# The second experts in pairs on TensorE's row halves, one tile at a time

## The diff under test

The last stage is rewritten. The weights `w1_1` of experts 2q and 2q + 1 now lie on rows 0 to 63 and 64 to 127, x is turned with its 64 features on both row halves (`xr` holds each row twice), and `up` issues the two experts of a pair one after the other, each on its 64 rows and into its own bank. The router does the same with two tiles. `down` now makes all 8 experts of one tile in one bank, begun by a product that puts b2 there: `b2_3` holds b2 as three bfloat16 rows whose sum is b2, made by `split_b2` on VectorE at the beginning of the first experts' stage. VectorE then multiplies the bank (8 x 64 columns) by the tile's shares in one operation and sums over the experts and h in a second (`multiply`, `total`); ScalarE puts h beside the products (`put_h`). The choice of the next chunk's experts is spread between these. At the beginning of the stage `spin` lets TensorE multiply ones into a bank that nobody reads. In the diff, removed lines of the last stage are left out (they are in the listing above).

```diff
--- before.py
+++ after.py
@@ -140,7 +140,6 @@
             for t in (S.w1c[D:128, 0:D], S.w1p[0:P, D:128], S.w1p[P:2 * P, :], S.w1p[2 * P:128, :], S.sg_w1[D:128, :], S.wx[D:128, :], S.ppT[P:2 * P, :],
                       S.ppT[2 * P:128, :], S.pcsT[D:128, :], S.w2c[0:D, ST:GT], S.w2c[D:128, 0:ST]):
                 st.done(V.memset(t, 0.0))
-            st.done(V.memset(S.w1_1[D:128, :, :], 0.0))
             st.done(V.memset(S.ones_bf[:, :], 1.0))
             st.done(V.memset(S.eps[:, :], EPS))
             st.done(V.memset(S.half_pi[:, :], HALF_PI))
@@ -287,10 +286,12 @@
              (S.wr0[:, :], A["wr0"]), (S.br0[:, :], A["br0"].partition_broadcast(128)),
              (L.wq[:, :, :], A["wq"].rearrange("h d e -> d h e")), (L.wk[:, :, :], A["wk"].rearrange("h d e -> d h e")),
              (L.wo[:, :, :], A["wo"].rearrange("o (h e) -> o h e", e=D)),
-             (S.gamma[:, :], col(A["gamma"])), (S.beta[:, :], col(A["beta"])), (S.wr1[:, :], A["wr1"]),
+             (S.gamma[0:D, :], col(A["gamma"])), (S.gamma[D:128, :], col(A["gamma"])), (S.beta[0:D, :], col(A["beta"])),
+             (S.beta[D:128, :], col(A["beta"])), (S.wr1[0:D, :], A["wr1"]), (S.wr1[D:128, :], A["wr1"]),
              (S.br1[:, :], A["br1"].partition_broadcast(128)),
-             (S.w1_1[0:D, :, :], A["w1_1"].rearrange("e d h -> d e h")), (S.w2_1[:, :, :], A["w2_1"].rearrange("e h d -> h e d")),
-             (S.b1_1[:, :], A["b1_1"].rearrange("e h -> h e")), (S.b2_1[:, :], A["b2_1"])]
+             (S.w1_1[0:D, :, :], A["w1_1"].rearrange("(q a) d h -> a d q h", a=2)[0]),
+             (S.w1_1[D:128, :, :], A["w1_1"].rearrange("(q a) d h -> a d q h", a=2)[1]), (S.w2_1[:, :, :], A["w2_1"].rearrange("e h d -> h e d")),
+             (S.b1_1[:, :], A["b1_1"].rearrange("e h -> h e")), (S.b2_row[:, :], A["b2_1"].rearrange("e d -> (e d)").partition_broadcast(3))]
     return L, pairs
 
 
@@ -1387,6 +1388,8 @@
         w2e = sb("w2e", [HID, 2, CH, D])
         hidT = sb("hidT", [HID, 2, CH, 128])
         ys = sb("ys", [128, 2, CH, D])
+        b2_part = sb("b2_part", [3, 3, E1 * D], BF16)
+        b2_rest = sb("b2_rest", [3, 2, E1 * D])
 
         loaded = [sem(f"slots_loaded{r}") for r in range(2)]
         stored = [sem(f"slots_stored{r}") for r in range(2)]
@@ -1399,6 +1402,7 @@
         relued = sem("relued")
         y_ready = sem("y_ready")
         y_copied = sem("y_copied")
+        split = Steps(S, sem("b2_split_steps"))
 
         rows_in = A["slot_x"].rearrange("(g k p) d -> g p k d", k=CH, p=128)
         rows_out = A["slot_y"].rearrange("(g k p) d -> g p k d", k=CH, p=128)
@@ -1491,6 +1495,21 @@
         def _(dve):
             V = nc.vector
 
+            def split_b2(eng):
+
+                split.start(eng)
+                do = split.do
+                do(V.tensor_copy(b2_part[:, 0, :], S.b2_row[:, :]))
+                do(V.tensor_tensor(b2_rest[:, 0, :], S.b2_row[:, :], b2_part[:, 0, :], ALU.subtract))
+                do(V.tensor_copy(b2_part[:, 1, :], b2_rest[:, 0, :]))
+                do(V.tensor_tensor(b2_rest[:, 1, :], b2_rest[:, 0, :], b2_part[:, 1, :], ALU.subtract))
+                do(V.tensor_copy(b2_part[:, 2, :], b2_rest[:, 1, :]))
+                do(V.tensor_scalar(b2_rest[:, 0, :], b2_part[:, 0, :], S.ident[0:3, 0:1], None, ALU.mult))
+                for k in (1, 2):
+                    do(V.scalar_tensor_tensor(b2_rest[:, 0, :], b2_part[:, k, :], S.ident[0:3, k:k + 1], b2_rest[:, 0, :],
+                                              ALU.mult, ALU.add))
+                do(V.tensor_copy(S.b2_3[:, :], b2_rest[:, 0, :]))
+
             def copy_w2(experts, r):
                 for k in range(CH):
                     V.tensor_copy(w2e[:, r, k, :], S.w2_0[:, bass.ds(experts[r * CH + k], 1), :].rearrange("p a d -> p (a d)")
@@ -1512,6 +1531,7 @@
             V.memset(xsT[D:128, :, :], 0.0).then_inc(padded, 1)
             dve.wait_ge(padded, 2)
             V.memset(xsT[D:D + 1, :, :], 1.0).then_inc(padded, 1)
+            split_b2(dve)
             dve.wait_ge(S.experts_in, 64)
             experts = owners(dve, 0, 2 * CH)
             for r in range(2):
@@ -1877,217 +1897,246 @@
 
 def second_experts_stage(nc, S, A, out):
 
...
+    NP2 = E1 // 2
     with ExitStack() as ctx:
         sb = lambda n, s, d=F32: ctx.enter_context(nc.sbuf_tensor(n, s, d))
         sem = lambda n: ctx.enter_context(nc.semaphore(n))
         r2 = sb("r2", [128, B])
...
+        xr = sb("x4", [128, 2, CH, 2, D])
         xT = sb("x4T", [128, 2, W])
         logits = sb("logits1", [128, CH, E1])
         top = sb("top1", [128, CH, 8])
         top_i = sb("top_i1", [128, CH, 8], U32)
         top_f = sb("top_f1", [128, CH, 2])
...
+        gap = sb("gap1", [128, CH])
         hot = sb("hot1", [128, 2, CH, E1])
         share = sb("share", [128, 2, CH, E1])
...
+        hid = sb("hid1", [HID, 2, E1, W])
+        parts = sb("parts", [128, 2, CH, D, E1 + 1])
         acc = sb("acc", [128, 2, CH, D])
 
...
         scaled = sem("r2_rooted")
+        x_made = sem("x4_made")
         turned = sem("x4_turned")
         x_copied = sem("x4T_copied")
         scored = sem("router1_scored")
...
+        logits_read = sem("logits1_read")
+        differed = sem("tops_differed")
+        tanhed = sem("gap_tanhed")
         hidden = sem("hidden1")
         gelued = sem("gelued1")
         y_ready = sem("y1_ready")
+        weighed = sem("y1_weighed")
+        summed = sem("y1_summed")
+        h_put = sem("h_put")
         sent = [sem(f"sent{r}") for r in range(2)]
...
+        dve_st = Steps(S, sem("experts1_dve_steps"))
 
         block = ctx.enter_context(nc.Block())
+
+        up_bank = lambda p, a: S.ps[2 * (p % 2) + a]
+        y_bank = lambda k: S.ps[4 + k % 2]
+        x_bank = S.ps[6]
+        score_bank = [S.ps[7], S.ps[6]]
 
         @block.vector
         def _(dve):
             V = nc.vector
+            st = dve_st
+            st.start(dve)
 
             def normed(c, r, reused):
...
                 if reused:
                     dve.wait_ge(turned, c - 1)
...
+                for k in range(CH):
+                    t = c * CH + k
+                    last = V.tensor_scalar(xr[:, r, k, :, :], bc(S.h[:, t, :].unsqueeze(1), [128, 2, D]), S.mean[:, t:t + 1],
+                                           r2[:, t:t + 1], ALU.subtract, ALU.mult)
+                last.then_inc(x_made, 1)
+
+            def logit(c):
                 dve.wait_ge(scored, c + 1)
...
+                for a in range(2):
+                    V.tensor_tensor(logits[:, :, :].rearrange("p (k a) e -> p a k e", a=2)[:, a],
+                                    score_bank[a][:, 0:2 * E1].rearrange("p (k e) -> p k e", e=E1),
+                                    bc(S.br1[:, :].unsqueeze(1), [128, 2, E1]), ALU.add).then_inc(logits_read, 1)
+
+            def best():
                 for k in range(CH):
                     st.done(V.max(top[:, k, :], logits[:, k, :]))
...
+
+            def where():
                 for k in range(CH):
                     st.done(V.max_index(top_i[:, k, :], top[:, k, :], logits[:, k, :]))
...
+                V.tensor_tensor(gap[:, :], top[:, :, 1], top[:, :, 0], ALU.subtract).then_inc(differed, 1)
+
+            def mark_best():
+                st.done(V.tensor_copy(top_f[:, :, :], top_i[:, :, 0:2]))
+
+            def mark_hot():
                 for j in range(2):
                     st.done(V.tensor_tensor(hot[:, j, :, :], bc(S.iota_free[:, 0:E1].unsqueeze(1), [128, CH, E1]),
                                             bc(top_f[:, :, j:j + 1], [128, CH, E1]), ALU.is_equal))
...
+
+            def spread():
+                st.done(V.tensor_tensor(hot[:, 1, :, :], hot[:, 1, :, :], hot[:, 0, :, :], ALU.subtract))
+
+            def gate(c):
                 dve.wait_ge(tanhed, c + 1)
...
+                st.done(V.tensor_scalar(gap[:, :], gap[:, :], 0.5, 0.5, ALU.mult, ALU.add))
+
+            def weigh():
+                st.done(V.tensor_tensor(hot[:, 1, :, :], hot[:, 1, :, :], bc(gap[:, :].unsqueeze(2), [128, CH, E1]), ALU.mult))
+
+            def shares(r):
+                st.done(V.tensor_tensor(share[:, r, :, :], hot[:, 0, :, :], hot[:, 1, :, :], ALU.add))
+
+            def multiply(c, r, k):
+                dve.wait_ge(y_ready, c * CH + k + 1)
+                V.tensor_tensor(parts[:, r, k, :, 0:E1].rearrange("p d e -> p e d"), y_bank(k).rearrange("p (e d) -> p e d", d=D),
+                                bc(share[:, r, k, :].unsqueeze(2), [128, E1, D]), ALU.mult).then_inc(weighed, 1)
+
+            def total(c, r, k):
+                if k == 0:
+                    dve.wait_ge(h_put, c + 1)
+                    if c >= 2:
+                        dve.wait_ge(sent[r], 16 * (c // 2))
+                dve.wait_ge(weighed, c * CH + k + 1)
+                V.reduce_sum(acc[:, r, k, :], parts[:, r, k, :, :], AX.X).then_inc(summed, 1)
+
+            def chunk(c, r, after, second):
+                multiply(c, r, 0)
```

(243 more changed lines are left out.)

72 lines of the change are left out of this document (removed).

## The program it belongs to

```python
mu = jnp.mean(x, axis=-1, keepdims=True)
var = jnp.mean(jnp.square(x - mu), axis=-1, keepdims=True)
xn = (x - mu) * jax.lax.rsqrt(var + EPS) * gamma + beta
logits = jnp.einsum('bsd,de->bse', xn, Wr) + br
top_vals, top_idx = jax.lax.top_k(logits, K)              # K = 2 of E = 8
w = jax.nn.softmax(top_vals, axis=-1)
w_full = jnp.einsum('bsk,bske->bse', w, jax.nn.one_hot(top_idx, E, dtype=w.dtype))
y = jnp.zeros(x.shape[:-1] + (DOUT,), x.dtype)
for e in range(E):                                        # D = 64, H = 128, DOUT = 64
    h = jax.nn.gelu(jnp.einsum('bsd,dh->bsh', xn, W1[e]) + b1[e], approximate=False)
    y_e = jnp.einsum('bsh,hd->bsd', h, W2[e]) + b2[e]
    y = y + y_e * w_full[..., e, None]
return h_in + y
```

## The kernel as it stood

| what | us |
|---|---|
| time, median of 3 | 887.86 |
| the profiled execution's own time | 888.22 |
| its span in the trace | 885.2 |
| TensorE busy, whole span | 552.8 |
| VectorE busy | 502.5 |
| ScalarE busy | 231.2 |
| beginning of the second experts' stage (first VectorE operation, L2005) | 735.50 |
| first products, L2053, busy in 690 to 886 us | 69.1 |
| second products, L2062, busy in the same stretch | 63.1 |
| sums of VectorE, L1978, busy in the same stretch | 55.0 |

### One profiled run, no edit

One profiled execution on the slowest core, in us unless ns is written; L12 is line 12 of the kernel. 1 busy time (PEld: TensorE's weight loads), 2 busy tenths in 40 slices (PEclk: granted clock), 3 DMA queues, 4 the chain that ended last, 5 costly groups with the idle time before them and its releaser, 6 DMA issues. The chain is left out here.

```text
span 885.2 us, 12279 instructions
## 1 busy us (share of the span) xinstructions
PE 552.8 (62%) x4080; PEld 402.8 (46%) x4080; DVE 502.5 (57%) x1726; ACT 231.2 (26%) x386; POOL 263.3 (30%) x371
## 2 busy tenths in 40 slices
PE   0786899600069847327007996243766756999998
PEld 0465456300057635026007996022434444777776
DVE  5786222389936669873004553154878753665564
ACT  0221121490011111001002432121543432443343
POOL 1111000186634210077753442636552000000000
PEclk9999999855578955555557998556887866999999
DMA  4160000000000063000003553101100000000000
GB/s 149 36 222 0 1 1 1 0 0 0 0 1 1 1 115 78 2 24 26 26 19 78 115 121 74 19 13 22 20 16 11 1 1 0 7 8 12 7 7 12
DMA packets 57413, 27.61 MB, mean 31 GB/s; under 512 B 47591, under 2 KB 54471, under 8 KB 56583
## 3 DMA queue, kind: packets, MB, share of 16 engines
q1 hardware_dynamic: 36360, 18.45, 8.4%
q10 hardware_dynamic: 16896, 4.20, 2.1%
q0 software_dynamic: 4096, 4.20, 1.9%
HBM read 15.29 MB, written 11.54 MB: 30 GB/s over the span
## 5 line engine op out<-in xcount | busy, mean ns | idle before, releaser
L1978 DVE SCALAR_TENSOR_TENSOR acc<-banks,share,acc 128x64 f32<-128x64 f32 x256 | 55.0, 277 | 47.0 <-PE banks L2062 44.9
L1305 POOL DMA_INDIRECT slot_x<-xn,slot_u x64 | 63.8, 997 | 41.1 <-DVE before L1255 21.9
L2062 PEld LDWEIGHTS banks<-w,hid 128*128 128x128 f32 x512 | 65.3, 192 | 23.1 <-issue 22.5
L1701 POOL DMA_INDIRECT yg<-slot_y,slot_u x64 | 62.1, 970 | 30.0 <-issue 18.2
L2053 PE MATMUL banks<-x4T,w 128*128 128x512 f32 x128 | 69.1, 635 | 0.0
L2062 PE MATMUL banks<-w,hid 128*128 128x64 f32 x512 | 63.1, 269 | 0.0
L2114 ACT ACTIVATE hid<-banks,b 128x512 f32<-128x512 f32 x64 | 43.8, 686 | 72.7 <-PE banks L2053 72.7
L1031 PE MATMUL banks<-ident,qk_rows 128*128 128x128 f32 x64 | 10.1, 310 | 76.5 <-POOL qk_rows L1003 76.5
L1429 PE MATMUL banks<-ident,xs 128*64 128x128 f32 x128 | 18.3, 289 | 48.3 <-DVE xsT L1514 48.2
L1527 POOL COPY w1e<-w 65x128 f32 x128 | 31.3, 290 | 52.8 <-PE banks L1438 39.5
L641 DVE TENSOR_TENSOR proj<-banks,proj_b 128x1300 f32<-128x1300 f32 x8 | 12.1, 1511 | 57.5 <-PE banks L689 57.5
(11 more groups left out here) (368 smaller groups left out, 1324.1 us busy)
## 6 DMA issues: line engine op xcount, KB each, us to landing
slot_x<-zeros SPq DMA_DIRECT2D x4, 1024.0 KB, 8.2
xs<-slot_x SPq DMA_DIRECT2D x32, 128.0 KB, 2.3
slot_y<-ys ACTq DMA_DIRECT2D x32, 128.0 KB, 2.0
x_bc<-in_x SPq DMA_DIRECT2D x1, 2048.0 KB
w<-in_w SPq DMA_DIRECT2D x1, 2048.0 KB
idx_bc<-idx_scratch SPq DMA_DIRECT2D x1, 1024.0 KB, 4.7
slot_x<-xn,slot_u POOLq DMA_INDIRECT x64, 2.1
yg<-slot_y,slot_u POOLq DMA_INDIRECT x64, 2.5
```

The lines of the kernel that those rows point to most:

```text
L1305: nc.gpsimd.indirect_dma_start(A["slot_x"], bass.IndirectOffsetOnAxis(ap=S.slot_u[:, c, b:b + 1], axis=0), S.xn[:, b, :], None).then_inc(s ...
L1701: nc.gpsimd.indirect_dma_start(yg[:, j, b, :], None, A["slot_y"], bass.IndirectOffsetOnAxis(ap=S.slot_u[:, j, b:b + 1], axis=0)).then_inc( ...
L1978: add_st.done(V.scalar_tensor_tensor(acc[:, r, k, :], S.ps[4 + e % 4][:, D * k:D * k + D], share[:, r, k, e:e + 1], acc[:, r, k, :], ALU.m ...
L2062: last = M(S.ps[4 + e % 4][:, D * k:D * k + D], hid[:, e % 4, T * k:T * k + T], S.w2_1[:, e, :], start=True, stop=True)
```

## On the chip

New time over old: 1.012, so slower.

The kernel after takes 899.22 us (median, 897.89 to 901.42), against 888.43 us before (886.01 to 890.84, with a fourth run beside the three told above): a ratio of 1.012 with a 95% interval of 1.010 to 1.014. It is slower by 10.8 us, where 857 us was forecast. The profiled execution took 898.9 us, its span is 897.2 us, and the mean granted clock is 0.744 (before 0.779).

What follows compares the result with a forecast made beforehand. TensorE was taken to set the last stage's pace at a granted clock of 1.00. From 887.9 us, 32 saved (periods 25, last chunk 6, beginning 1) and 1 added for the bias split give 857 us; 847 to 872 in 8 of 10 cases.

Steps and rivals of the forecast that it cites:

- the multiplies of ones: At the last stage's beginning: TensorE's multiplies of ones were given no gain; the beginning as a whole wins about 1 us.
- 6 us saved in the last chunk: End of the last stage: the last chunk, its first products already done, saves some 6 us.
- 12.9: Last stage, one chunk of four tiles on TensorE: 12.9 us after the change, 4.2 less than the 17.13 before.
- row halves work side by side: Last stage's first products: two share TensorE's row halves, so a chunk's eight take 3.6 us instead of 7.3.
- The second products: Last stage: a chunk's 32 second products stay untouched at 0.216 us each, 6.9 us.
- The bias: Last stage: bias products stay at about 1.0 us a chunk, as one wide product a tile.
- the router: Last stage: the router's 0.98 us a chunk may halve; 0.7 us was put into the chunk's sum.
- 149.7 - 32: Last stage's saving of 32 us: six whole periods save 25 us, the last chunk some 6, the beginning about 1.
- VectorE's sum over 576 columns: Last stage, each tile: VectorE's sum takes about 0.75 us, off the path.
- its multiply: Last stage, each tile: VectorE's multiply of 512 columns takes about 0.7 us, off the path.
- The strongest way to slower: Last stage: serial halves, VectorE's strided operations at double cost and waited for; period 18.3 us, ending at 893; slower 0.03.
- The split of the bias: First experts' beginning: nine dependent VectorE steps that split the bias may cost 1 to 2 us.

## Looking back

### Why the prediction was wrong

**The main cause: TensorE lost its full clock at the stage's beginning and got it back only 68 us later.** The forecast laid out every term at a granted clock of 1.00 and gave the multiplies of ones, and the clock with them, nothing. The step that failed is that one. TensorE idled for 2.12 us between the second turn of x and the first products of the second chunk, the clock fell at 748.3 us from 2.4 to 1.2 GHz and stayed there until 816.5 us, 68.2 us in which TensorE was never short of work. A chunk took 26.1 us in that stretch and 14.3 us behind it, so it cost 68.2 x (1 - 14.3 / 26.1) = 31 us. With ten more multiplies of ones in the idle stretch, and nothing else changed, the clock held from 742 to 854 us and the kernel took 871.2 us, 28 us less than the change and 2.1% less than the kernel before.

**That the idle wait drops the clock is shown.** In all five kernels that had this wait (2.11 or 2.12 us), whatever their multiplies of ones and the order or the rows of their first products, the clock fell between 0.2 us before the wait's end and 2.3 us behind it; in both kernels in which ten multiplies of ones filled it the clock stayed at 1.00 for over 110 us.

**Why it stayed down so long is open, and that decided most of the time.** With all multiplies of ones left out the slow stretch was 37.5 us and the kernel took 885.3 us; with ten more in front of the first turn, the idle stretch left alone, it was 13.6 us and the kernel took 875.1 us, only 3.9 us more than with the wait filled. In these two kernels and in the change the clock rose behind the same piece of work, the turn of x with a pair of first products behind it, 3 us long at half the clock: the second time that piece came, the first, and the third. The order of the work behind the wait is the same in all three; what differs is the moment of the fall, from just before the wait's end to 2.3 us behind it. The Trainium skill says on the page "TensorE: Matmul & The Clock Gate", in "What's actually happening", that the window in which the monitor behind the clock looks runs freely and does not start anew with the kernel. That equal work raises the clock at one moment and not at another agrees with that. That one kernel's executions hardly differ does not follow from it: ten executions of the kernel without ones lay within 4.0 us, where one chunk more at half the clock would have added 26.1 - 14.3 = 11.8 us.

**So the multiplies of ones did harm as placed in the change.** They raised the clock at 738 us, but without them it rose in the head as well (at 744.0 us, during the last of the first chunk's four pairs of first products), and they ended before the wait behind which it was lost. Leaving them out made the kernel 13.9 us faster, by the shorter slow stretch. Why the stretch was shorter is part of what is open: 26 multiplies, ten more and all of them ahead of the wait, made it shorter still.

**The end of the stage.** The last chunk has no first products between its tiles. Behind the last first products came 5.1 us of second products, and the clock fell at 881.4 us, with TensorE busy. The last three tiles took 892.83 - 880.87 = 12.0 us where 3 x (1.93 + 0.32) = 6.75 were due at the full clock. The forecast counted 6 us saved in the last chunk and missed these 5.2 us. In the kernel before, where first products stand between the second ones to the end, the clock held. In the kernel with two pairs of first products and then two tiles in turns, the clock fell nine times inside such a run of two tiles, which says the same, though three runs of that length left it alone.

**A chunk at the full clock: 14.3 us and not 12.9.** That row halves work side by side was right, but a pair cost 1.06 us and not 0.91 (4 x 0.15 = 0.6 us); against 1.77 us for two products over all rows, measured in a kernel that went back to those, this is a factor of 1.67. Two pairs issued in a row took 1.92 us, 0.20 less than two single ones, so part of the 1.06 may be paid on the change from second to first products. The Trainium skill's page "TensorEngine Tiling (Array Packing)", in "Key Properties", says that changing the tiling mode drains the engine; that fits, but no run here isolates it. The second products, which the forecast called untouched, cost 1.93 us for eight and not 1.73 (0.8 us a chunk). Neither the sum in the bank nor the row halves between them is the reason: they still cost 1.93 us in a kernel whose second products overwrite the bank and in the one whose first products span all rows. The bias was 0.32 us a tile and not 0.25 (0.3 us), and the router 0.34 us and not 0.7.

**The account.** The stage was forecast at 149.7 - 32 = 117.7 us and took 162.8, 45.1 more. The slow stretch gives 30.8 (30.6 by the comparison with the stage whose wait was filled), the end 5.2, and seven chunks of 1.4 us more give 9.8: 45.8 us.

**What was right.** TensorE did set the pace. VectorE's sum over 576 columns cost 0.75 us as forecast; its multiply cost 1.07 us and not 0.7, off the path. The strongest way to slower, serial halves with a slow VectorE, did not occur; the time came out slower by a way that was not named. (Its period of 18.3 us doesn't follow from the forecast's own terms: serial halves give 16.6 us, and VectorE's two operations doubled give 2 x 5.8 + 4.2 = 15.8 us.) The split of the bias in front of the first experts took VectorE 5 us and was expected to cost 1 to 2: from the memsets just ahead of it to the last stage's beginning the kernel took 735.50 - 464.38 = 271.1 us before and 734.37 - 463.37 = 271.0 after, so nothing.

### What to carry to other kernels

A busy TensorE isn't a fast one: before a saving is counted at the full clock, ask for every idle stretch of the new order, above all at a stage's beginning, whether the clock survives it, and whether the mix behind it can bring it back soon. Fillers belong into the wait itself. Ahead of it their worth could not be foreseen here: 16 cost 13.9 us against none, 26 won 10.3 us against none, and in both kernels the clock fell all the same. It may also be that a stage whose dense products are made cheaper has less of the work that raises the clock: with the first products over all rows the clock was back 3.4 us after its fall. No run isolates that.

### What was not expected of the hardware

- The same mix of work runs on at either level: 68 us at 1.2 GHz in one kernel and 112 us at 2.4 GHz in another, TensorE busy nearly throughout in both (67.98 of 68.20 us and 110.62 of 112.00).
- A TensorE that never idles can lose the clock: in a run of second products, 64 columns each, it fell from 1.00 to 0.50, 4.9 to 9.5 us behind the last first products in the last chunk of the change and of its variants, and 2.8 to 3.6 us behind the run's beginning in the kernel with two tiles in a row. Three runs of 4.5 us there did not drop it.
- A run of eight products, each loading 128x128 and streaming 64 columns, cost 1.93 us with a new moving operand for every product against 1.73 us with four in a row sharing one; the cause is open.
- VectorE's multiply of 512 columns out of a bank, written with a stride of nine words, took 1.07 us, where one of 640 columns in the kernel before took 0.82 us.
